# Indirect DMAs of a mixture of experts: table columns as indices, and straight code instead of a loop

### Which function is being tuned?

```python
def _L0_ffn_ref(x, Wr, br, W1, b1, W2, b2):      # x (4, 1024, 256), E = 8, H = 512
    tokens = x.reshape(-1, d)                      # 4096 tokens
    probs = jax.nn.softmax(tokens @ Wr + br, axis=-1)
    expert = jnp.argmax(probs, axis=-1)
    max_prob = jnp.take_along_axis(probs, expert[:, None], axis=-1)
    h = jax.nn.relu(jnp.einsum('td,edh->teh', tokens, W1) + b1[None])
    y = jnp.einsum('teh,ehd->ted', h, W2) + b2[None]
    out = jnp.take_along_axis(y, expert[:, None, None], axis=1)[:, 0, :]
    return (out * max_prob).reshape(x.shape)

x = x + 0.5 * _L0_ffn_ref(_layernorm(x), Wr, br, W1, b1, W2, b2)
x = x + _L0_attn_ref(_layernorm(x), W_key, W_query, W_value, W_proj)
x = x + 0.5 * _L0_ffn_ref(_layernorm(x), Wr, br, W1, b1, W2, b2)
```

### Which lines change?

Before, GpSimd copies one column of the table into a small index buffer, waits for its own copy, and gives the buffer to the indirect DMA. After, the column of the table itself is the index. Since the column's number must then be a constant, the loop (`Fori`, 8 turns of 4 blocks) is written out: all 39 blocks are straight code on GpSimd. The order of gathers and scatters and the waits on the other engines stay as they were. The loops of the other engines aren't touched.

```diff
--- before.py
+++ after.py
@@ -564,8 +564,6 @@
         h_rest = [sb(f"h_rest{u}", [P, KH, P], F32R) for u in range(2)]
         y_rows = [sb(f"y_rows{u}", [P, D]) for u in range(2)]
         b2 = sb("b2", [P, E, D])
-        x_token = [sb(f"x_token{u}", [P, 1], I32) for u in range(AHEAD)]
-        y_token = [sb(f"y_token{u}", [P, 1], I32) for u in range(2)]
         x_cols_ps = ps("x_cols_ps", [P, KD, P])
         h_ps = ps("h_ps", [P, HID])
         h_cols_ps = ps("h_cols_ps", [P, KH, P])
@@ -574,7 +572,6 @@
 
         b2_in = sem("b2_in")
         x_in = [sem(f"slot_x_in{u}") for u in range(AHEAD)]
-        token_copied = sem("token_copied")
         x_turned = sem("x_turned")
         x_rounded = sem("x_rounded")
         x_split = sem("x_split")
@@ -600,42 +597,28 @@
 
         @block.gpsimd
         def _(pool):
-            def copy_token(dst, table, j, n):
-
-                nc.gpsimd.tensor_copy(dst[:], table[:, bass.ds(j, 1)]).then_inc(token_copied, 1)
-                pool.wait_ge(token_copied, n)
-                pool.sem_inc(k.passed, 1)
-
-            def fetch(j, u, n, fresh=False):
-                if not fresh:
+            def fetch(j):
+                if j >= AHEAD:
                     pool.wait_ge(x_turned, j - (AHEAD - 1))
                     pool.sem_inc(k.passed, 1)
-                copy_token(x_token[u], k.slot_token, j, n)
                 nc.gpsimd.indirect_dma_start(
-                    out=x_rows[u][:], out_offset=None, in_=k.xn_tok,
-                    in_offset=bass.IndirectOffsetOnAxis(ap=x_token[u][:], axis=0)).then_inc(x_in[u], 16)
-
-            def send(j, u, n):
+                    out=x_rows[j % AHEAD][:], out_offset=None, in_=k.xn_tok,
+                    in_offset=bass.IndirectOffsetOnAxis(ap=k.slot_token[:, j:j + 1],
+                                                        axis=0)).then_inc(x_in[j % AHEAD], 16)
+
+            def send(j):
                 pool.wait_ge(y_copied, j + 1)
                 pool.sem_inc(k.passed, 1)
-                copy_token(y_token[u], k.slot_out, j, n)
                 nc.gpsimd.indirect_dma_start(
-                    out=k.y_tok, out_offset=bass.IndirectOffsetOnAxis(ap=y_token[u][:], axis=0),
-                    in_=y_rows[u][:], in_offset=None).then_inc(y_out[u], 16)
+                    out=k.y_tok, out_offset=bass.IndirectOffsetOnAxis(ap=k.slot_out[:, j:j + 1], axis=0),
+                    in_=y_rows[j % 2][:], in_offset=None).then_inc(y_out[j % 2], 16)
 
             for j in range(AHEAD):
-                fetch(j, j, j + 1, fresh=True)
-            TURNS = (SLOT_BLOCKS - AHEAD) // AHEAD
-            with pool.Fori(0, TURNS) as i:
-                for u in range(AHEAD):
-                    j = i * AHEAD + u
-                    fetch(j + AHEAD, u, j * 2 + (AHEAD + 1))
-                    send(j, u % 2, j * 2 + (AHEAD + 2))
-            for j in range(TURNS * AHEAD, SLOT_BLOCKS):
-                more = j + AHEAD < SLOT_BLOCKS
-                if more:
-                    fetch(j + AHEAD, j % AHEAD, j * 2 + (AHEAD + 1))
-                send(j, j % 2, j * 2 + (AHEAD + 2) if more else SLOT_BLOCKS + j + 1)
+                fetch(j)
+            for j in range(SLOT_BLOCKS):
+                if j + AHEAD < SLOT_BLOCKS:
+                    fetch(j + AHEAD)
+                send(j)
             pool.wait_ge(y_out[0], 16 * (PAIRS + 1))
             pool.wait_ge(y_out[1], 16 * PAIRS)
```

### What does the profiler show before the change?

The page is one execution under the profiler, slowest core; times in us unless marked ns, Lnnn a source line. Parts: engine busy times, 40 slices in busy tenths (PEclk is TensorE's granted clock), DMA queues, the critical chain, the costliest instruction groups (busy, mean ns, idle before and its releaser), DMA issues. The chain is left out here.

```text
span 1216.6 us, 22545 instructions
## 1 busy us (share of the span) xinstructions
PE 985.6 (81%) x6399; PEld 592.4 (49%) x6400; DVE 844.5 (69%) x1925; ACT 571.7 (47%) x993; POOL 444.1 (37%) x714
## 2 busy tenths in 40 slices
PE   4519999937888599999999999999997626999960
PEld 2307777726665134444443444444424315878750
DVE  6785666638889488877886788867833875666644
ACT  3413434415554356656665566646675212444320
POOL 2744656542433112212221222222221753555640
PEclk9658999977999699999998999999999756999995
DMA  9712212232794965533454444440001732222118
GB/s 294 226 38 86 66 62 64 65 95 88 263 325 174 134 83 76 79 52 53 71 71 70 71 71 71 71 71 19 20 1 53 250 113 65 66 63 66 60 53 276
DMA packets 91200, 121.55 MB, mean 100 GB/s; under 512 B 11088, under 2 KB 61296, under 8 KB 90864
## 3 DMA queue, kind: packets, MB, share of 16 engines
q1 hardware_dynamic: 78640, 95.85, 33.6%
q0 software_dynamic: 7488, 20.46, 5.5%
q10 hardware_dynamic: 4992, 4.22, 1.0%
HBM read 76.32 MB, written 43.78 MB: 99 GB/s over the span
## 5 line engine op out<-in xcount | busy, mean ns | idle before, releaser
L872 DVE TENSOR_REDUCE top_scores<-side 128x1 f32<-128x512 f32 (+3 forms) x570 | 350.5, 656 | 101.8 <-PE side L862 76.1
L1453 ACT ACTIVATE p_v<-s_ps 128x1024 f32<-128x1024 f32 (+3 forms) x384 | 301.2, 815 | 174.0 <-PE s_ps L1594 172.1
L856 PE MATMUL side<-k,q 96*128 96x512 bf16 (+2 forms) x720 | 210.7, 334 | 9.3 <-DMA k<-k_parts 8.1
L1594 PE MATMUL s_ps<-q,k 99*128 99x512 bf16 (+3 forms) x768 | 190.5, 331 | 6.9 <-DMA q<-top_rows 3.5
L1405 POOL TENSOR_SCALAR_AFFINE_SELECT p_v<-p_v 128x256 f32<-128x256 f32 x256 | 102.5, 406 | 186.1 <-ACT p_v L1453 184.8
L1576 PE MATMUL sum_ps<-p_v,v 128*32 128x512 f32 (+3 forms) x1536 | 166.6, 506 | 2.0 <-POOL p_v L1405 1.8
L856 PEld LDWEIGHTS side<-k,q 96*128 96x128 bf16 x720 | 63.5, 98 | 163.6 <-issue 100.9
L661 ACT CAST h_high<-h_cols 128x256 fp32r<-128x256 f32 x156 | 63.5, 407 | 154.8 <-DVE h_cols L713 146.8
L713 DVE TENSOR_SCALAR h_cols<-h_cols_ps,b_t 128x128 f32<-128x128 f32 x312 | 88.0, 345 | 61.2 <-PE h_cols_ps L778 61.2
L1386 POOL TENSOR_TENSOR ao<-a_back,norm 128x256 f32<-128x256 f32 x32 | 19.8, 620 | 225.7 <-DVE norm L1510 225.7
L614 POOL DMA_INDIRECT x_rows<-xn_tok,x_token x78 | 78.2, 1003 | 64.4 <-POOL x_token L605 55.4
(11 more groups left out here) (190 smaller groups left out, 1714.6 us busy)
## 6 DMA issues: line engine op xcount, KB each, us to landing
raw<-in_L_ffn_W_dram SPq DMA_DIRECT2D x64, 256.0 KB, 3.7
q<-q_parts SPq DMA_DIRECT2D x96, 128.0 KB, 4.6
k<-k_parts SPq DMA_DIRECT2D x96, 128.0 KB, 7.2
xn_tok<-xn SPq DMA_DIRECT2D x16, 512.0 KB, 4.4
v_rows<-p_v SPq DMA_DIRECT2D x16, 512.0 KB, 8.3
v<-v_rows SPq DMA_DIRECT2D x16, 512.0 KB, 9.0
q_parts<-p_parts SPq DMA_DIRECT2D x8, 768.0 KB, 3.6
k_parts<-p_parts SPq DMA_DIRECT2D x8, 768.0 KB, 4.3
```

Source lines behind the costliest of these rows:

```text
L856: last = nc.tensor.matmul(bank[:, m * keys:(m + 1) * keys], q[0:LANES, hd, i * P:(i + 1) * P], kk[0:LANES, hd, h * HALF:h * HALF + keys], ...
L872: return nc.vector.reduce_max(k.top[:, h, hd:hd + len(pieces), i], bank[:, 0:len(pieces) * keys].rearrange("q (m n) -> q m n", n=keys), AX_X)
L1453: nc.scalar.activation(probs[t % 2][:, p, :, 0:n], s_ps[p][:, :, 0:n], ACT.Exp).then_inc(probs_made[p], 1)
L1594: last = nc.tensor.matmul(s_ps[p][:, a, 0:n], kk[G % GROUPS][:, p * 2 + a, j * P:(j + 1) * P], q[G % GROUPS][:, p * 2 + a, first:first + n ...
```

### How fast was the old version?

| what | value |
|---|---|
| time, median of 3 runs | 1218.58 us (1215.33 to 1221.61) |
| the profiled execution's own time | 1218.36 us |
| its span in the profile | 1216.6 us |
| mean granted clock of TensorE | 0.908 of full speed |
| TensorE busy | 985.6 us, 81% |
| VectorE busy | 844.5 us, 69% |
| ScalarE busy | 571.7 us, 47% |
| GpSimd busy | 444.1 us, 37% |
| indirect gathers on GpSimd | 78, 78.2 us busy, 64.4 us idle before them |
| indirect scatters on GpSimd | 78, 77.5 us busy, 64.3 us idle before them |
| copies of indices on GpSimd | 156, 36.2 us busy |

### Faster or slower?

Run time went down by 3.2%.

The kernel after takes 1178.43 us (median of 4 runs, 1175.48 to 1178.87), the kernel before 1218.16 us in the same comparison: a ratio of 0.9677, 95% interval 0.9651 to 0.9703, 39.7 us less. The profiled span fell from 1216.6 to 1173.8 us.

What follows compares the result with a forecast made beforehand. GpSimd's issues were taken to bound the expert stages. Gains of 42 us over both layers and 1.6 us at the ends took 1218.6 to 1175 us, given as 1176 for small waits; range 1164 to 1192 us.

Steps and rivals of the forecast that it cites:

- TensorE's pace: Expert stages: 3.49 us from one block's transposes to the next, read early in the stage, becomes the limit after the change.
- GpSimd's new cycle: Expert stages: without the copy and its wait, an issue takes about 1.62 us and a block's two 3.24 us.
- GpSimd's back-to-back issues: Expert stages before: copy 0.20, gap 0.83, indirect DMA 0.99 us; 2.02 us an issue, 4.04 us a block, bounding the stage.
- What the change removes from each issue: On GpSimd: the copy, 0.20 us, and the wait for its own result, put at 0.2 us.
- the DMA's preparation: GpSimd's gap ahead of each indirect DMA: 0.63 us of the 0.83 us was expected to stay.
- the price of the wait: GpSimd waiting for its own result: 0.2 us, as seen idle at the identity's affine_select on its own memset.
- The forecast's own second case: GpSimd's whole gap stays: a block takes 3.64 us, the gain is 31 us, the time 1187 us.
- The ends: First gather and last scatter of each layer, hidden by nothing: up to 0.4 us gained each, 1.6 us in all.
- The way to a slower kernel: GpSimd's straight code must be fetched: at 0.55 us lost an issue, 70 blocks pay 0.3 us each, 1240 us; slower 0.03.

### Why was the prediction right, and where it missed?

**The main cause.** The kernel became 39.7 us faster (1218.16 to 1178.43 us, ratio 0.9677, 0.9651 to 0.9703) because GpSimd's two indirect DMAs of a block had been the longest cycle of the expert stages, at 2.02 us each, and they had been that long because each was held until GpSimd's own index copy, just ahead of it, was seen to be done. With all copies and the loop kept, but each copy made one issue earlier, the kernel took 1179.72 us; with the loop written out and the copies and waits kept, 1215.49 us (the kernel before took 1216.82 us beside these two).

**The time.** 1176 us were forecast, with a range of 1164 to 1192 us; 1178.43 us were measured. The path to it was right: GpSimd's cycle bound the stage, and TensorE's pace took over. Two sizes in it were off, that of GpSimd's new cycle, which was too long and did no harm, and that of TensorE's pace, which was a little too short and made the forecast gain too large.

**What bound the stage before.** The prediction said that GpSimd's back-to-back issues did (4.04 us a block), though TensorE was busy for 95% of a steady stretch and GpSimd for 60%. This was right: with one of the three products of the first expert matmul left out of the kernel before, the time stayed (1218.56 against 1216.82 us), and TensorE's waits for gathers grew from 10.8 to 24.9 us in the first stage. The Trainium skill (Perfetto Trace Analysis, Identifying the Most-Contended Engine) says to find the bottleneck by the share of time that an engine spends executing, and to judge TensorE's headroom not by its busy matmul time but by its arithmetic against the peak and by its weight loads. Here both matmul time and weight loads point to TensorE (matmuls 95% of the stretch, weight loads 79%, GpSimd 60%), and the measurement decides for GpSimd.

**What the change removes from each issue.** The prediction took 0.40 us, the copy and 0.2 us of waiting for it, and let 0.63 us of the gap stay as the DMA's preparation, so 1.62 us an issue. This is the step that missed most. It took the price of the wait from an affine_select that waited 0.2 us for its own memset; that row is read rightly, but a wait ahead of an indirect DMA cost more. In the kernel after, a gather starts 0.30 us after the scatter ahead of it ends, 1.29 us from start to start with the scatter's 0.99 us. A scatter that waits for VectorE's rows still starts 0.83 us after they are ready (131.48 to 132.31 us). So the 0.83 us is what a DMA needs after the last thing it waits for, whoever makes it; with nothing to wait for, 0.5 us of it are not seen, and must lie under the DMA before. With each copy made one issue earlier, a DMA likewise started 0.15 us after a copy that it didn't wait for. The copy cost 0.20 us and the wait for it 0.53 us, 0.73 us for each issue. The Trainium skill (Perfetto Trace Analysis, DMA Instruction — SWDGE (GPSIMD)) has an instruction decoded before it waits, and the move to GpSimd's processors and the start there come only once all its semaphores are satisfied. The trace agrees in that a DMA that was held starts 0.83 us after its release and one that wasn't 0.30 us after its predecessor; it doesn't show what the 0.53 us are made of.

**Why the miss cost nothing.** With 3.24 us a block as predicted, or about 2.6 us for two issues that nothing holds, GpSimd is under TensorE's 3.48 us, which then counts. It is a threshold: with the copy and its wait put back for the scatters alone GpSimd needs 3.32 us a block, and the kernel took 1177.66 us, the whole gain. The forecast's own second case, in which the whole 0.83 us gap stays, had GpSimd at 3.64 us, above the threshold; so the size of the wait could have mattered, and the error fell on the side where it didn't.

**TensorE's pace as the new limit.** The prediction took 3.49 us from one early pair of blocks. Blocks 3 to 38 took 3.54 us on average in the first mixture, 19.4 us less than before, where 21 us were forecast; from block 2 on, the two mixtures gave 38.1 us, not 42. Most single blocks take 3.47 to 3.50 us, but every eighth takes 3.8 to 3.9 us (blocks 12, 20 and 28 of the first mixture). These are the first blocks transposed in each new turn of TensorE's loop of eight blocks; the pair that the prediction read lay ahead of the first turn. The turn alone isn't the cause: with one product left out and constant weight addresses, and the same loop, these three blocks took 3.00 to 3.02 us, and with the product left out alone 3.75 to 3.88 us. So the long blocks need the register-computed addresses as well; what happens at the turn stays open.

**Is it multiplying that sets this pace?** By these runs yes, but with a second limit close behind. With one product of the first expert matmul left out of the kernel after, 0.46 us less multiplying a block, the time fell by 7.7 us, not by the 34 us that multiplying alone would give. With TensorE reading its weights at constant addresses as well, it fell by 30.0 us more, to 1140.76 us, at 3.02 us a block. Adding the product's 0.46 us gives 3.48 us again (an estimate; constant addresses with all products weren't run). So TensorE sets the pace after the change, and its instructions with register-computed addresses are a second limit, at about the same pace, that shows once there is less to multiply.

**The ends.** Up to 0.4 us each were forecast for the first gather and the last scatter of a mixture. The last scatter of the first mixture started 0.79 us after its rows were ready in place of 1.14 us, so 0.35 us; the first gather of the first mixture started at 88.29 us in place of 88.40, so 0.1 us. Both mixtures together thus gained about 0.9 us here, if the second is like the first, and not 1.6.

**The way to a slower kernel.** The forecast feared that straight code has to be fetched. Neither the kernel after nor the one with only the loop written out (1215.49 us, ratio to the kernel before 0.9995, 0.9979 to 1.0011) shows any cost of it.

### What carries over to other kernels?

An engine that is 60% busy can be the bottleneck. Add up its cycle for one round of work, gaps included. Then look at the busiest engine while buffers filled ahead are still being used up: that shows the pace it is able to keep. If the first is longer than the second, it binds. On the engine whose cycle binds, avoid an instruction that waits for the one just ahead of it on the same queue: use the operand in place, or make it one issue earlier into a second buffer, which gave about the same gain here with loop and copies kept. Once the cycle is under the next engine's, stop: half of this change would have done.

### What did the runs show of the hardware that was not expected?

- An indirect DMA on GpSimd starts 0.83 us after the last thing it waits for, be it GpSimd's own copy or VectorE's rows, but only 0.30 us after the DMA ahead of it when nothing holds it. Its duration in the profile (0.97 to 1.00 us) is the same in both cases. The Trainium skill (Perfetto Trace Analysis, GPSIMD Engine Instruction) advises to time GpSimd's instructions by the spacing of their starts and not by their durations; the trace agrees, with 2.02 us an issue before and 1.29 us after, from the start of one DMA to the next, at the same duration.
- With one product of the first expert matmul left out, TensorE's weight loads stood idle ahead of the transposes for 6.5 us in 80 us with no releaser in the profile, and constant weight addresses brought the mean block from 3.51 to 3.05 us. With all products kept no such idle time stood ahead of the transposes.
- A TensorE that could finish a block 0.6 us sooner can look 95% busy, since late matmuls are shown longer. Its weight loads told more: 79% of the stretch before, 90% after.
